# The last expert pair of a mixture of experts: rows kept in SBUF and added to their tokens by one-hot products

## The diff under test

The last pair (31) is no longer scattered. Its token numbers go into `who`; GpSimd writes the numbers 0 to 1023 into a piece of the weight ring; VectorE compares the two, which gives a 0/1 matrix `hot` of rows by tokens; and TensorE multiplies `hot` with the pair's weighted rows, one product for each tile and each block of up to 128 rows, and adds the result to the tile's sum in PSUM. The pair before it (30) is scattered to `parts` like all others, and the loads of `parts` wait for its scatters too. The region `late`, its zero fill, its loads and its sums go. The shared expert's products no longer wait for the loads.

```diff
+        iota_n = ring[:, 0, 0:N]
+        hot = ring[:, 1:3].rearrange("p u m -> p (u m)")[:, 0:4 * N].rearrange("p (e j n) -> p e j n", e=2, j=2)
...
-            for region, n in ((parts_d, TOPK), (late_d, LATE)):
-                sp.dma_start(region.rearrange("(p t k) d -> p t (k d)", p=P, k=PITCH)[:, :, 0:n * D],
-                             zeros[:, 0:2 * D].unsqueeze(1).broadcast_to((P, NT * n // 2, 2 * D))).then_inc(s_fill, 16)
+            sp.dma_start(parts_d.rearrange("(p t k) d -> p t (k d)", p=P, k=PITCH)[:, :, 0:TOPK * D],
+                         zeros[:, 0:2 * D].unsqueeze(1).broadcast_to((P, NT * TOPK // 2, 2 * D))).then_inc(s_fill, 16)
...
             sp.wait_ge(s_added, PAIRS - UNROLL + 4)
-            for u in range(UNROLL - LATE_PAIRS):
+            for u in range(UNROLL - 1):
                 landed(PAIRS - UNROLL + u, u)
             for t in range(NT):
                 sp.dma_start(parts[:, t], parts_t[:, t]).then_inc(s_part[t], 16)
-            for u in range(UNROLL - LATE_PAIRS, UNROLL):
-                landed(PAIRS - UNROLL + u, u)
-            for t in range(NT):
-                sp.dma_start(late[:, t], late_t[:, t]).then_inc(s_late[t], 16)
...
                 for u in range(UNROLL):
+                    if in_place(u, last):
+                        pool.wait_ge(s_de, 2 * (PAIRS - UNROLL) + 2)
+                        pool.iota(iota_n, pattern=[[1, N]], base=0, channel_multiplier=0,
+                                  allow_small_or_imprecise_dtypes=True).then_inc(s_iota, 1)
+                        break
                     for e in range(2):
-                        put(e, q + u, u, late_of(u, last) is not None)
+                        put(e, q + u, u)
...
+            def both(sizes_of):
+                blocks = [(e, j, m) for e in range(2) for j, m in enumerate(sizes_of[e]) if m]
+                for t in range(NT):
+                    for e, j, m in blocks:
+                        pe.matmul(ps[:, t, 0:D], hot[0:m, e, j, t * P:(t + 1) * P], ye[0:m, UNROLL - 1, e, j],
+                                  start=False, stop=False)
+            for t in range(NT):
+                if t == 6:
+                    pe.wait_ge(s_ya, 2 * PAIRS + 2)
+                pe.matmul(ps[:, t, 0:D], ident[:], shared[:, t], start=True, stop=False)
+            full = full_of(pe, PAIRS - 1)
+            pe.wait_ge(s_hot, 2)
+            by_size(pe, full[0], lambda *m: by_size(pe, full[1], lambda *n: both((m, n))))
             for t in range(NT):
                 pe.wait_ge(s_part[t], 16)
-                if t == 6:
-                    pe.wait_ge(s_ya, 2 * PAIRS + 2)
-                for n, v in enumerate([shared[:, t]] + [parts[:, t, k] for k in range(BY_PE)]):
-                    pe.matmul(ps[:, t, 0:D], ident[:], v, start=n == 0, stop=False)
-            for t in range(NT):
-                pe.wait_ge(s_late[t], 16)
-                for k in range(LATE_BY_PE):
-                    mm = pe.matmul(ps[:, t, 0:D], ident[:], late[:, t, k], start=False, stop=k == LATE_BY_PE - 1)
+                for k in range(BY_PE):
+                    mm = pe.matmul(ps[:, t, 0:D], ident[:], parts[:, t, k], start=False, stop=k == BY_PE - 1)
                 mm.then_inc(s_sum, 1)
...
+            full = full_of(dve, PAIRS - 1)
+            dve.wait_ge(s_iota, 1)
+            dve.wait_ge(s_meta, 2 * PAIRS)
+            dve.wait_ge(s_de, 2 * (PAIRS - 1))
+            for e in range(2):
+                def hot_rows(first, rest):
+                    for j, m in ((0, first), (1, rest)):
+                        if m:
+                            ins = dve.tensor_scalar(hot[0:m, e, j], iota_n[0:m], who[0:m, e, j:j + 1], None, ALU.is_equal)
+                    ins.then_inc(s_hot, 1)
+                by_size(dve, full[e], hot_rows)
...
             for i, ts in enumerate(quarter):
-                for t in range(2 * i, 2 * i + 2):
-                    dve.wait_ge(s_late[t], 16)
-                link(dve.tensor_tensor(parts[:, ts, 2], parts[:, ts, 2], late[:, ts, LATE - 1], ALU.add))
                 if i > 0:
                     finish(i - 1)
                 dve.wait_ge(s_sum, 2 * (i + 1))
```

More of the change, by code:

```diff
@@ L66 @@
 QUARTERS = 4
-LATE_PAIRS = 2
-LATE = 2 * LATE_PAIRS
 BY_PE = 2
-LATE_BY_PE = LATE - 1
 FAR = 65536.0
 PITCH = 8
-TOKEN_BITS = (N - 1) * PITCH | int(FAR)
+PITCH_BITS = 3
 STRUCK = -2.0
@@ L167, in program @@
         parts = R[:, 0:NT * TOPK * D].rearrange("p (t k d) -> p t k d", t=NT, k=TOPK)
-        late = ring[:, :, :].rearrange("p u m -> p (u m)")[:, 0:NT * LATE * D].rearrange("p (t k d) -> p t k d", t=NT, k=LATE)
+        iota_n = ring[:, 0, 0:N]
+        hot = ring[:, 1:3].rearrange("p u m -> p (u m)")[:, 0:4 * N].rearrange("p (e j n) -> p e j n", e=2, j=2)
         scratch = ring[:, :, :].rearrange("p u m -> p (u m)")[:, 0:8 * 8 * P].rearrange("p (b n) -> p b n", b=8)
@@ L187, in program @@
         target = sb("target", [P, UNROLL, 2, 2], U32)
+        who = sb("who", [P, 2, 2])
         weight = sb("weight", [P, UNROLL, 2, 2])
@@ L288, in program @@
         s_part = [sem(f"s_part{t}") for t in range(NT)]
-        s_late = [sem(f"s_late{t}") for t in range(NT)]
+        s_iota = sem("s_iota")
+        s_hot = sem("s_hot")
         s_far = sem("s_far")
@@ L335, in program @@
         parts_d = nc.dram_tensor("parts", (PITCH * N, D), F32, kind="Internal").ap()
-        late_d = nc.dram_tensor("late", (PITCH * N, D), F32, kind="Internal").ap()
         slots_p = slots.rearrange("(q e s) r -> q e s r", e=2, s=CAP)
         parts_t = parts_d.rearrange("(t p k) d -> p t k d", p=P, k=PITCH)[:, :, 0:TOPK]
-        late_t = late_d.rearrange("(t p k) d -> p t k d", p=P, k=PITCH)[:, :, 0:LATE]
         SCAT = NT * TOPK
@@ L348, in turns, with in_place @@
             body((TURNS - 1) * UNROLL, TURNS - 1, True)
-        def late_of(u, last):
-            return u - (UNROLL - LATE_PAIRS) if last and u >= UNROLL - LATE_PAIRS else None
+        def in_place(u, last):
+            return last and u == UNROLL - 1
         def up_of(f, j):
@@ L545, in _ @@
                 return
-            pool.wait_ge(s_fill, 48)
+            pool.wait_ge(s_fill, 32)
             for t in range(NT):
@@ L559, in _, with put @@
             pool.wait_ge(s_sizes, 1)
-            def put(e, pair, u, in_late):
+            def put(e, pair, u):
                 def rows_of(first, rest):
@@ L567, in rows_of @@
                             pool.sem_inc(s_go)
-                            out, top_row = (late_d, PITCH * N - 1) if in_late else (parts_d, PITCH * N - 1)
                             pool.indirect_dma_start(
-                                out=out, in_=ye[0:m, u, e, j],
+                                out=parts_d, in_=ye[0:m, u, e, j],
                                 out_offset=bass.IndirectOffsetOnAxis(ap=target[0:m, u, e, j:j + 1], axis=0),
-                                in_offset=None, bounds_check=top_row, oob_is_err=False
+                                in_offset=None, bounds_check=PITCH * N - 1, oob_is_err=False
                             ).then_inc(s, 16)
@@ L1299, in _, with take_slots @@
                 dve.tensor_copy(vmix[:, n % 2].rearrange("p c d -> p (c d)"), ps[:, bank_of(j)]).then_inc(s_fd, 1)
-            def take_slots(u, uses, n, added, full, region=None):
+            def take_slots(u, uses, n, added, full, resident=False):
                 b = u % 2
@@ L1318, in take @@
                             ins = dve.tensor_copy(weight[0:m, u, e, j:j + 1], xe[0:m, u, e, j, D + 1:D + 2])
-                        if region is not None:
+                        if resident:
                             far.then_inc(s_far, 1)
-                            dve.wait_ge(s_far, 2 * region + (2 - e))
+                            dve.wait_ge(s_far, 2 * (1 - e) + 1)
                             for j, m in present:
                                 at = target[0:m, u, e, j:j + 1]
-                                ins = dve.tensor_scalar(at, at, TOKEN_BITS, 2 * region + e,
-                                                        ALU.bitwise_and, ALU.bitwise_or)
+                                ins = dve.tensor_scalar(at, at, PITCH_BITS, None, ALU.logical_shift_right)
+                            ins.then_inc(s_far, 1)
+                            dve.wait_ge(s_far, 2 * (1 - e) + 2)
+                            for j, m in present:
+                                ins = dve.tensor_copy(who[0:m, e, j:j + 1], target[0:m, u, e, j:j + 1])
                         ins.then_inc(s_meta, 1)
@@ L1353, in body @@
                         take_slots((u + 1) % UNROLL, turn + ((u + 1) // UNROLL + 1), 2 * q + (2 * u + 4), q + (u + 2),
-                                   next_full, late_of(u + 1, last))
+                                   next_full, in_place(u + 1, last))
                     full = next_full
             turns(dve, body)
+            full = full_of(dve, PAIRS - 1)
[9 more added lines that the diff above has]
```

(4 more changed lines are left out.)

## What the kernel has to compute

```python
topk_w, topk_idx = jax.lax.top_k(scores, 6)          # scores: (1024, 64)
# each expert e takes the tokens that chose it, at most 192:  buf (64, 192, 256)
g = jnp.einsum('ecd,efd->ecf', buf, w_gate)
u = jnp.einsum('ecd,efd->ecf', buf, w_up)
eo = jnp.einsum('ecf,edf->ecd', jax.nn.silu(g) * u, w_down)
gathered = eo[se, pos_c] * (sw * valid)[:, None]     # the row of each (token, expert), weighted
y = jnp.zeros_like(x).at[st].add(gathered)           # summed into its token st
ffn = y + shared_swiglu(hidden_states)
out = x + attention(xn) * silu(ffn)                  # the end of the layer
```

## The kernel as it stood

| | us |
|---|---|
| median of 3 runs | 455.77 (454.79 to 457.74) |
| the profiled execution's own time | 453.99 |
| its span | 452.3 |
| TensorE (PE) busy | 409.9, 91% of the span |
| VectorE (DVE) busy | 253.5, 56% |
| ScalarE (ACT) busy | 153.3, 34% |
| GpSimd (POOL) busy | 175.7, 39% |

### Its profile

How to read it: one execution, slowest core, us unless ns; L and a number is a source line. 1 busy time by engine, 2 the same in 40 slices (tenths; PEclk the granted TensorE clock), 3 DMA queues, 4 the chain that set the end, 5 groups by cost and what they waited for, 6 DMA issues and landing times.

```text
span 452.3 us, 9001 instructions
## 1 busy us (share of the span) xinstructions
PE 409.9 (91%) x2014; PEld 300.1 (66%) x2015; DVE 253.5 (56%) x675; ACT 153.3 (34%) x321; POOL 175.7 (39%) x184
## 2 busy tenths in 40 slices
PE   0999998968979897999989999999999999999684
PEld 0544443326856545448868998899889888897463
DVE  4999999999885968512122332434233313343356
ACT  1794021120234660511223343443344333443001
POOL 8980000048112067777604334253534343535100
PEclk9999999998999889899999999999999999999999
DMA  7999999963020012222246987899789957943993
GB/s 257 335 320 271 319 372 410 331 216 110 1 64 1 1 52 102 105 97 86 72 119 220 290 281 215 293 325 292 236 246 316 313 158 262 284 133 113 416 409 141
DMA packets 49662, 97.05 MB, mean 215 GB/s; under 512 B 6765, under 2 KB 24933, under 8 KB 49633
## 3 DMA queue, kind: packets, MB, share of 16 engines
q1 hardware_dynamic: 43632, 85.17, 58.7%
q0 software_dynamic: 5856, 11.54, 7.4%
q10 hardware_dynamic: 144, 0.01, 0.0%
HBM read 60.95 MB, written 39.93 MB: 223 GB/s over the span
## 4 chain that ended last, share of the span: by engine, by line
PE 54%; DVE 20%; POOL 10%; issue 7%; DMA 6%; ACT 1%; ACTq 1%; POOLq 1%; SPq 0%; DVEq 0%
PE ps L952 20%; POOL slots L554 9%; PE ps L970 8%; PE ps L971 7%; PE ps L767 5%; PE ps L812 4%; PE ps L864 4%; PE ps L779 3%; DMA ring<-late 3%; DVE ring L1076 2%; PE ps L822 2%; DVE ring L1071 2%; DVE H L1030 1%; DMA late<-H,target 1%; DVE stats L1000 1%
## 5 line engine op out<-in xcount | busy, mean ns | idle before, releaser
L569 POOL DMA_INDIRECT parts<-H,target x73 | 70.2, 962 | 117.1 <-ACT H L732 72.6
L952 PE MATMUL ps<-A,ring 128*112 128x128 f32 (+3 forms) x768 | 100.5, 287 | 1.6 <-issue 1.3
L952 PEld LDWEIGHTS ps<-A,ring 128*112 128x112 f32 (+1 forms) x768 | 95.7, 182 | 8.6 <-issue 7.5
L1345 DVE TENSOR_TENSOR H<-ps,L 64x128 f32<-64x128 f32 (+1 forms) x64 | 19.8, 309 | 113.9 <-ACT L L721 111.2
L554 POOL DMA_INDIRECT slots<-R,addr_u x48 | 48.7, 1014 | 34.2 <-issue 34.2
L732 ACT ACTIVATE H<-ps,weight 128x256 f32<-128x256 f32 (+1 forms) x79 | 35.6, 470 | 55.1 <-PE ps L971 53.5
L970 PE MATMUL ps<-ring,L 112*128 112x256 f32 (+1 forms) x158 | 48.5, 388 | 0.6 <-DVE L L1348 0.4
L971 PE MATMUL ps<-ring,H 128*128 128x256 f32 (+1 forms) x158 | 47.1, 379 | 0.0
L791 PE MATMUL ps<-xT,W 128*128 128x512 f32 (+1 forms) x88 | 39.2, 598 | 4.8 <-DVE H L1030 3.6
L721 ACT ACTIVATE L<-ps 112x256 f32<-112x256 f32 (+1 forms) x64 | 26.0, 408 | 50.0 <-PE ps L952 48.8
L791 PEld LDWEIGHTS ps<-xT,W 128*128 128x128 f32 (+1 forms) x88 | 15.9, 187 | 27.7 <-issue 26.1
(11 more groups left out here) (168 smaller groups left out, 583.7 us busy)
## 6 DMA issues: line engine op xcount, KB each, us to landing
ring<-in_wgu SPq DMA_DIRECT2D x32, 704.0 KB, 4.6
slots<-zeros SPq DMA_DIRECT2D x1, 12384.0 KB, 52.4
A<-slots SPq DMA_DIRECT2D x64, 129.0 KB, 3.3
ring<-in_wda SPq DMA_DIRECT2D x32, 224.0 KB, 4.9
parts<-zeros SPq DMA_DIRECT2D x1, 6144.0 KB, 66.2
R<-parts SPq DMA_DIRECT2D x8, 768.0 KB, 11.9
late<-zeros SPq DMA_DIRECT2D x1, 4096.0 KB, 38.3
ring<-in_wdc SPq DMA_DIRECT2D x32, 128.0 KB, 5.4
```

The costliest lines, as they stand in the source:

```text
L569: pool.indirect_dma_start(out=out, in_=ye[0:m, u, e, j], out_offset=bass.IndirectOffsetOnAxis(ap=target[0:m, u, e, j:j + 1], axis=0), in_o ...
L952: mm = pe.matmul(out, rgu[u][:, e, c, lo:lo + m], xeT[:, b, e, c, 0:n], start=c == 0, stop=c == DC - 1)
```

## Forecast, written ahead of the run

The tail bounds the kernel: DMA's last transfer, then VectorE's four quarters. Loads issued 6.5 us later, at 419.4, plus 18 us give 437.4, additions end about 439.3, then 13.9 us: 0.9 us slower, 456.6 us, range 453.2 to 459.6.

## Measured

The kernel now needs 0.55% more time.

| | before | after |
|---|---|---|
| median of 20 runs, us | 455.35 (453.54 to 457.74) | 457.61 (456.20 to 459.67) |
| ratio | | 1.0055, 95% interval 1.0042 to 1.0067 |
| the profiled execution's own time, us | 453.99 | 457.49 |
| its span, us | 452.3 | 455.8 |

What follows compares the result with a forecast made beforehand.

Steps and rivals of the forecast that it cites:

- The direction and the mechanism: Tail: 0.9 us slower, as 6.5 us of waiting and uncovered additions replace about 10 us of late loads.
- the loads go out 6.5 us later: Main loads, waiting for the third pair's scatters, are issued at about 419.4 us instead of 412.89.
- 18 us from the issue of the first main load to the last landing: Main loads alone: 15.2 us for 6.29 MB at 415 GB/s, 18 us with start and landing, ending at 437.4.
- the same sum: Tail's end: later issue of main loads, 18 us of loading, last quarter's additions to about 439.3, then 13.9 us.
- about 10 us of late loads leave the path: Tail after the main loads: removing the 4 MB of late loads takes about 10 us off the path.
- another way: End time built from main loads' issue at 419.4, landing at 437.4, additions to about 439.3, then 13.9 us.
- the chain of the four quarters is the same in both kernels: From the first final addition to the span's end, both kernels do the same, 13.9 us.
- the added products hide beside the loads: TensorE in the tail: 16 added products, about 0.44 us each, 7 us, hidden beside the transfers.
- the early zero fill is beside the path: Start of the kernel: the late region's removed zero fill is early, and no wait near it is on DMA.

Runs made afterwards that it cites:

- the kernel with straight products: The changed kernel with TensorE's branches over the last pair's row counts taken out, 16 products per expert issued straight on: 457.87 us, ratio to before 1.0062.

## Afterwards

### Why the prediction was right, and which of its terms were not

The time went up because the main loads (6.29 MB, the six rows of each token) must now wait until the rows of the third pair of the last turn are scattered, and this delay is larger than what the removed late rows had cost on the path. With that wait and those scatters taken away (and that pair's rows left out of the sum) the kernel took 451.14 us, against 457.87 us with them, in otherwise equal kernels: 6.7 us. The kernel before took 454.78 us on the same chip: without the wait, the new way is only 3.6 us faster. 6.7 against 3.6 is the loss, 3.1 us by these runs and 2.3 us between the medians of 20 runs. The late loads themselves lasted long, but what they had held up was short.

Point by point:

- The prediction said 456.6 us, 0.9 us slower, and within 1%. Measured were 457.61 us and a ratio of 1.0055, 1.0042 to 1.0067. The direction and the mechanism held. The increase, 2.3 us between the medians, was more than twice the forecast one, and it was called one that can hardly be measured: the interval lies clear of 1.
- It said that the loads go out 6.5 us later, since they wait 2.27 us from the start of the last scatter of their region. The trace has 2.48 us (417.99 to 420.47), on a tail that began 0.91 us later in that execution. Between the starts of the last scatters of the two regions, 6.46 us lay before the change, as the forecast had it. This term held within 0.2 us.
- It estimated 18 us from the issue of the first main load to the last landing, from 15.2 us of pure transfer at 415 GB/s and 2.8 us of start and landing. This is the term that was mis-sized: the trace has 19.85 us. Four other kernels without late loads agree: 19.57 us with the branches over the row counts taken out, 19.79 with the wait for the third pair taken out too, 19.86 with the zero fill put back and, up to TensorE's first use of the last tile, 19.44 with VectorE finishing quarter after quarter. Start and landing are therefore about 4.6 us. Since the end time rested on this term, it makes most of the difference to the forecast: with the measured terms in the same sum (6.67 us of delay in place of 6.5, 19.85 in place of 18, a chain of 13.50 in place of 13.9) the increase is 2.59 us and not 0.9. In the trace of the kernel that didn't wait for the third pair, 0.7 us of that pass before the data start, about 1.4 us are lost in the first 5 us at some 300 GB/s, about 1.8 us while the last packets straggle, and about 0.5 us pass from the last data to VectorE's start. The Trainium skill, page "DMA: Bandwidth & Descriptors", section "Anatomy of one DMA", fits a transfer from GpSimd's path with about 2 us plus its bytes at 436 GB/s. By that an estimate for these loads, taken as one transfer, would be 16.4 us; the trace does not agree for this row of eight from SyncE, which took 19.85 us.
- It said that about 10 us of late loads leave the path. That step failed, although the end time had been worked out by another way and did not rest on it. Before the change, the first final addition started 4.18 us after the start of the last quarter's partial sums (434.19 to 438.37); after it, 1.98 us. What lay between is in the trace of before: the partial sums, 0.61 us of waiting for the first quarter's late rows, their addition, and 0.93 us of waiting for TensorE's products on them.

```profile
436.75 0.69 DVE L1375 TENSOR_TENSOR R<-R,ring 128x512 f32<-128x512 f32 x1 [0.61 <-DMA ring<-late]
...
440.01 0.69 DVE L1364 TENSOR_TENSOR R<-A 128x512 f32<-128x512 f32 x1
```

The late loads and what was done with their rows thus held up the first final addition by 2.20 us only: for the later three quarters of them VectorE waited 0.22 us in all, while it and ScalarE finished quarters. With 1.45 us less from the loads' issue to the last partial sums (21.30 to 19.85 us; whether the late loads or the late scatters beside them had cost that, no run tells apart) and 0.43 us less in the chain of quarters, the two traces show 4.1 us that left the path, where the run without the wait shows 3.6 (with the one-hot work in its place). What had been hidden beside the chain gives nothing back when it goes. With one late pair kept in place of the one-hot products the kernel took 459.21 us, and there the way from the loads' issue to the first final addition was only 1.04 us longer.
- It said that the chain of the four quarters is the same in both kernels, 13.9 us. It was 13.50 us. An addition of late rows had stood between a quarter's final addition and its finish: from the first final addition to its quarter's product it took 1.64 us before (438.37 to 440.01) and 1.39 us after (442.30 to 443.69).
- It said that the added products hide beside the loads. They did, though more lay there than was thought. TensorE stood still for 5.78 us before them and then needed 9.08 us in place of 7. With the branches over the row counts taken out, the products took 7.07 us right behind the shared expert's, and the time did not move (457.87 us, ratio 1.0062, 1.0039 to 1.0085). The slack was there: TensorE added the loaded rows of eight tiles in 7.07 us from 437.34 on, so by an estimate from these two numbers it had the first quarter's sums at about 439.1, and VectorE began its first final addition at 442.30.
- It said that the early zero fill is beside the path. With the fill put back the ratio was 1.0069 (1.0040 to 1.0097), not lower than without it.

The change also leaves VectorE's order as it was: all four partial sums, and only then the first finish. Beside late loads that order probably cost little: VectorE's partial sums were done at 436.14 us, and the first late rows were there at 436.75. No run tried the other order there. With the late loads gone, the whole chain of 13.5 us stands behind the last load. Finishing a quarter before the next one's sums took the kernel, with TensorE's branches out as well, to 452.24 us, a ratio to before of 0.9939 (0.9918 to 0.9961). That is 5.6 us below the kernel with only the branches out.

### What to carry to other kernels

A transfer that ends late has a price only as far as the work behind it cannot start without it: look at the first piece that is needed, here the first quarter, and not at the length of the transfer. When rows are moved from a late group to the main one, the whole main group inherits their wait. And when the last wait of a tail goes, look at the order in which the engine behind it works: what was chosen to fill a wait may now stand wholly behind the last landing.

### What the runs showed of the hardware that was not expected

Ahead of the one-hot products TensorE reads the last pair's row counts and takes nested branches over blocks of 16 to 32 products. It stood still there for 5.78 us, while the loads ran (DMA share 0.96 from 422.6 to 428.4 us). With the fill put back it was 5.97 us, and with reading and branches taken out nothing. At the short branches of the expert loop the weight loads of the same trace stood still for 0.33 to 0.39 us, for instance here, against 6.18 us ahead of the one-hot products:

```profile
411.41 0.19 PEld L967 LDWEIGHTS ps<-ring,L 112*64 112x64 f32 x2 [0.33 <-issue]
```

The loop reads row counts for each pair too, and the trace has no idle time of TensorE there, so the long branches are the likelier cause; no run took out one without the other. The Trainium skill, page "Runtime: NRT & Kernel Launch", section "Instruction fetch mechanics", says that a taken branch whose target lies outside the fetched window makes the engine wait for a DMA fetch. The trace neither shows this nor speaks against it: an instruction transfer runs between 426.0 and 426.5 us, about 2 us ahead of the products, but the kernel without the branches has one between 427.0 and 427.5 us too, with TensorE busy all the while.

The granted clock fell with the idle stretch. Windows of the changed kernel (us; busy by engine; granted clock; DMA share; GB/s):

```profile
424.00:428.00 4.00, 0.00 (x0) 0.00 (x0) 0.00 (x0) 0.00 (x0) 0.00 (x0) 0.69 0.95 334
428.00:432.00 4.00, 3.58 (x9) 2.86 (x9) 1.92 (x2) 0.00 (x0) 0.00 (x0) 0.50 1.02 420
```

And one of the kernel with straight products:

```profile
425.00:430.00 5.00, 5.00 (x25) 4.41 (x24) 0.00 (x0) 0.00 (x0) 0.00 (x0) 1.00 0.99 355
```

TensorE idled from 422.65 us on. The clock was at 0.50, which is 1.2 GHz, when its products began at 428.43, and the 16 of them took 9.08 us. In the kernel without the idle stretch it stayed at 1.00, 2.4 GHz, and they took 7.07 us. It was the standing still that went with the fall, and not the branches: in the kernel with one late pair and no one-hot products TensorE waited 6.20 us for the first loaded tile, and the clock was at 0.50 from 425 to 430 us as well. So a stretch that was itself harmless also made the work behind it slower, here within the slack.
